# Cross-attention and a mixture of experts: routes spread by DMA from DRAM instead of by TensorE, and a reordered seam

### Which function is being tuned?

```python
x = x + xattn(layernorm(x), ctx, ctx, mask, Wq, Wk, Wv, Wo, bo)      # 16 heads of 64, causal
h = layernorm(x).reshape(-1, 128)                                      # 4096 tokens
shared = (silu(h @ ws_gate) * (h @ ws_up)) @ ws_down                   # 128 -> 64 -> 128
scores = sigmoid(h @ gate_w.T)                                         # 16 experts
w, idx = top_k(scores, 2)
route = zeros(T, 16); route[t, idx] = 2.5 * w / (w.sum(-1) + 1e-20)
g = einsum('th,ehm->etm', h, w_gate)                                   # 16 x (128 -> 64)
u = einsum('th,ehm->etm', h, w_up)
eo = einsum('etm,emh->eth', silu(g) * u, w_down)
x = x + einsum('te,eth->th', route, eo) + shared
```

### What does the change do?

The selection matrix and the eight `spread` matmuls of a quad are gone. The route is turned on PE, copied to 16 rows of SBUF, and stored to a DRAM tensor `routes`; SyncE then loads it, one DMA for each expert with the row repeated over 64 partitions, into a ring of eight SBUF tiles, one for each block, each refilled for the next quad after DVE has used it. DVE multiplies by that tile. The route is no longer split into high and low halves. The second layer norm moves from DVE to ACT (scale and bias) and runs two quads ahead; logits are made in block 0, the choice in blocks 1 to 4, the turn of the routes in block 6, for the next quad. The turned output has its own PSUM bank. All low parts of the last quad are made on POOL. In the last four pairs the layer norm and turn of quad 0, the logits, the choice and the splitting of the expert weights move to earlier places, and half of the last pair's heads are added at its start. The core of the diff:

```diff
-        sel_f = craw_flat.rearrange("p (n r) -> p n r", n=8)
-        sel = pt_lo[:]
-        route_t = pt_hi[:, 0:4, :].rearrange("p n t -> p (n t)")
...
+        ring = keys_flat[:, 0:4096].rearrange("p (n t) -> p n t", n=8)
...
+        x2_f = ctr[:].rearrange("p a t -> p (a t)")
+        xn2_first = keys_flat[:, 3328:3328 + QT].rearrange("p (n d) -> p n d", n=4)
+        xn2 = probs[:, 0].rearrange("p h k -> p (h k)")[:, 0:QT].rearrange("p (n d) -> p n d", n=4)
+        route_t = probs[:, 1].rearrange("p h k -> p (h k)")[0:EXPERTS, 0:QT]
+        x2_bank, route_bank, y_bank = bank[6], bank[5], bank[4]
...
+            def route_ready(quad):
+                sp.wait_ge(route_stored, 16 * (quad + 1))
+
+            def load_spread(quad, n):
+                for a in range(2):
+                    sp.dma_start(ring[a * MID:(a + 1) * MID, n, :],
+                                 routes[bass.ds(quad, 1), 2 * n + a, :].to_broadcast([MID, QT])
+                                 ).then_inc(spread_in[n], 16)
+
+            def store_out(quad):
                 sp.wait_ge(out_made, quad + 1)
                 sp.dma_start(out[:, bass.ds(4 * quad, 4), :], out_sb).then_inc(out_stored, 16)
+
+            def quad_body(quad, first):
+                route_ready(quad + 1)
+                for n in range(8):
+                    if n == 6 and not first:
+                        store_out(quad - 1)
+                    sp.wait_ge(scaled, 8 * quad + n + 1)
+                    load_spread(quad + 1, n)
+
+            sp.wait_ge(ffn_lo_made, 4)
+            route_ready(0)
+            for n in range(8):
+                load_spread(0, n)
+            quad_body(0, True)
+            with sp.Fori(1, QUADS - 1) as quad:
+                quad_body(quad, False)
+            store_out(QUADS - 2)
+            store_out(QUADS - 1)
...
+                    if last and s == 1:
+                        split_ctx(group + 1, 1 - parity, i + parity)
                     if not (last and s == 3):
                         halves = (0,) if late else (0, 1)
                         shift(pair + 1, (s + 1) % 2, halves)
+                        if last and s == 1:
+                            weight_low(0)
+                        if last and s == 2:
+                            weight_low(2)
                         normalise(pair + 1, (s + 1) % 2, halves)
+                        if last and s == 1:
+                            weight_low(1)
...
+            def quad_body(quad, first, ahead):
+                for n in range(BLOCKS):
+                    if n > 0:
+                        hid_low(quad, n - 1)
+                    if n in (3, 4, 5, 6) and first:
+                        deviation2(GROUPS - 7 + n)
+                    if n == BLOCKS - 1:
+                        hid_low(quad, n)
+                        if ahead:
+                            x2_low(quad + 2)
...
+            def gate_up(quad, n, ahead=True):
 
                 hi = x2_hi[:, bass.ds(quad, 1), :].rearrange("p a t -> p (a t)")
                 lo = x2_lo[:, bass.ds(quad, 1), :].rearrange("p a t -> p (a t)")
-                q = n % 2
-                step_no = BLOCKS * quad + n
-
-                if n < BLOCKS - 1:
-                    at_least(pe, prod_made, step_no - 1 if n > 1 else step_no - 2)
-                if isinstance(quad, int) and quad == 0 and n == 0:
-                    pe.wait_ge(r_lo_made, 4 * PAIRS - 3)
                 if n == BLOCKS - 1:
-                    at_least(pe, hid_made, 8 * quad + n - 1)
-                    three(spread_bank[q][:], wg_hi[:, n, :], wg_lo[:, n, :], hi, lo).then_inc(gate_done, 1)
+                    if ahead:
+                        pe.wait_ge(route_copied, quad + 2)
+                    three(route_bank[:], wg_hi[:, n, :], wg_lo[:, n, :], hi, lo).then_inc(gate_done, 1)
                     return
+                q, bank_free = n % 2, BLOCKS * quad + (n - 1 if n >= 2 else n - 2)
+                if n == 0:
+                    pe.wait_ge(x2_lo_made, quad + 1)
+                at_least(pe, silu_made, bank_free if n != 1 else BLOCKS * quad - 1)
                 three(gate_bank[q][:], wg_hi[:, n, :], wg_lo[:, n, :], hi, lo).then_inc(gate_done, 1)
-                at_least(pe, hid_made, 8 * quad + n - 1)
-                three(up_bank[q][:], wu_hi[:, n, :], wu_lo[:, n, :], hi, lo)
-
-            def spread(quad, n):
-
-                q = n % 2
-                if n == 0:
-                    pe.wait_ge(route_copied, quad + 1)
-                    pe.wait_ge(sel_made, 1)
-                    at_least(pe, prod_made, BLOCKS * quad)
-                nc.tensor.matmul(spread_bank[q][:], sel[:, n, :], route_t, start=True, stop=True
-                                 ).then_inc(up_done, 1)
+                at_least(pe, prod_made, bank_free if n != 1 else BLOCKS * quad - 1)
+                three(up_bank[q][:], wu_hi[:, n, :], wu_lo[:, n, :], hi, lo).then_inc(up_done, 1)
...
+            def turn_y(quad):
+                pe.wait_ge(y_copied, quad + 1)
+                at_least(pe, out_made, quad)
+                for k in range(4):
+                    ins = nc.tensor.transpose(y_bank[:, k * P:(k + 1) * P], y_t[:, k * P:(k + 1) * P], ident[:])
+                ins.then_inc(y_turned, 1)
+
+            def quad_body(quad, first, ahead):
                 for n in range(BLOCKS):
-                    if n == 0:
-                        pe.wait_ge(x2_lo_made, quad + 1)
+                    gate_up(quad, n, ahead > 0)
+                    if first and n == 0:
+                        pe.wait_ge(r_lo_made, 4 * PAIRS)
+                        pe.wait_ge(attn_copied, GROUPS - 1)
+                        pe.wait_ge(x2_made, GROUPS - 1)
+                        add_heads(1, range(HEADS // 2))
+                        turn_route(0, route_bank)
+                        add_heads(1, range(HEADS // 2, HEADS))
+                    if n == 0 and ahead >= 1:
+                        logits(quad + 1, x2_bank)
                     if first and n == 1:
-                        spread(quad, n)
-                        continue_first(quad)
-                        continue
-                    up(quad, n)
-                    if first and n == 0:
-                        rest_of_attention()
-                        up(quad, 1)
-                        turn_route(0, score_bank[0])
-                    elif n == 0:
-                        turn_route(quad, misc)
-                    elif n < BLOCKS - 1:
-                        spread(quad, n)
+                        pe.wait_ge(x2_made, GROUPS - 1)
+                        turn_attn(GROUPS - 1, acc[:, GT:2 * GT])
                     if n >= LAG:
                         down(quad, n - LAG)
                     elif not first:
                         down(quad - 1, BLOCKS - LAG + n)
-                    if n == 0:
-                        spread(quad, n)
-                    if n == 1 and not last:
-                        turn_x2(quad + 1, misc)
-                    if n == 2 and not last:
-                        logits(quad + 1, misc)
+                    if n == 6 and ahead >= 1:
+                        turn_route(quad + 1, route_bank)
                     if n == 5 and not first:
-                        turn_y(quad - 1, last)
-
-            def continue_first(quad):
-
-                pe.wait_ge(x2_made, GROUPS - 1)
-                turn_x2(quad + 1, misc)
-                turn_attn(GROUPS - 1, acc[:, GT:2 * GT])
-
-            def turn_y(quad, last):
-                pe.wait_ge(y_copied, quad + 1)
-                if not last:
-                    pe.wait_ge(logit_made, quad + 3)
-                for k in range(4):
-                    ins = nc.tensor.transpose(misc[:, k * P:(k + 1) * P], y_t[:, k * P:(k + 1) * P], ident[:])
-                ins.then_inc(y_turned, 1)
+                        turn_y(quad - 1)
+                    if n == 7 and ahead == 2:
+                        pe.wait_ge(logit_made, quad + 2)
+                        turn_x2(quad + 2, x2_bank, xn2)
...
+            def layer_norm2(quad, into):
+                act.wait_ge(rstd2_made, 2 * quad + 2)
+                if not isinstance(quad, int) or quad >= 2:
+                    act.wait_ge(x2t_done, quad)
+                for k in range(4):
+                    last = nc.scalar.activation(into[:, k, :],
+                                                xall[:, bass.ds(4 * quad + k, 1), :].rearrange("p a d -> p (a d)"),
+                                                ACT.Identity,
+                                                bias=shift2[:, bass.ds(4 * quad + k, 1), :].rearrange("p a b -> p (a b)"),
+                                                scale=rstd2[:, bass.ds(4 * quad + k, 1), :].rearrange("p a b -> p (a b)"))
+                last.then_inc(xn2_made, 1)
...
+            def route_out(quad):
                 act.wait_ge(route_turned, quad + 1)
-                copy(route_t, src[:]).then_inc(route_copied, 1)
```

(240 more changed lines are left out.)

85 lines of the change are left out of this document (31 added, 54 removed).

### What did one profiled run look like?

One profiled execution on the slowest core, in us unless ns is written; L12 is line 12 of the kernel. 1 busy time (PEld: TensorE's weight loads), 2 busy tenths in 40 slices (PEclk: granted clock), 3 DMA queues, 4 the chain that ended last, 5 costly groups with the idle time before them and its releaser, 6 DMA issues.

```text
span 562.0 us, 11119 instructions
## 1 busy us (share of the span) xinstructions
PE 529.4 (94%) x3388; PEld 420.3 (75%) x3388; DVE 454.1 (81%) x1062; ACT 327.0 (58%) x599; POOL 319.0 (57%) x314
## 2 busy tenths in 40 slices
PE   7989999999999999999999984898999999999996
PEld 4767787887887887877878854786878777787774
DVE  5699887887888878878878888669797797977865
ACT  2657666666656756756666654534645546455463
POOL 2646657647647656656666644635645556455551
PEclk9999999999999999999999998799999999999999
DMA  8041011011001101101100300000000000000001
GB/s 256 18 149 38 2 38 39 6 33 37 17 20 37 32 5 37 37 0 37 37 0 28 119 1 1 1 1 1 0 20 0 19 19 0 19 0 19 19 0 39
DMA packets 10502, 16.62 MB, mean 30 GB/s; under 512 B 1714, under 2 KB 5874, under 8 KB 10354
## 3 DMA queue, kind: packets, MB, share of 16 engines
q1 hardware_dynamic: 9840, 15.05, 8.5%
q10 hardware_dynamic: 642, 1.32, 0.7%
HBM read 14.27 MB, written 2.10 MB: 29 GB/s over the span
## 4 chain that ended last, share of the span: by engine, by line
PE 70%; DVE 17%; issue 6%; ACT 3%; POOL 2%; DVEq 1%; DMA 1%; ACTq 0%; POOLq 0%
PE bank L438 14%; PE bank L440 14%; PE bank L439 14%; PE bank L479 9%; PE bank L499 8%; PE bank L488 5%; DVE keys L1216 4%; PE bank L691 2%; DVE picked L1193 1%; DVE r_lo L938 1%; PE bank L529 1%; PE bank L537 1%; DVE craw L1228 1%; DVE marked L1188 1%; PE bank L459 1%
## 5 line engine op out<-in xcount | busy, mean ns | idle before, releaser
L412 POOL TENSOR_TENSOR r_lo<-keys,r_hi 128x512 fp32r<-128x512 f32 (+1 forms) x69 | 89.4, 1300 | 85.4 <-ACT r_hi L767 85.4
L938 DVE TENSOR_TENSOR r_lo<-bank,r_hi 128x512 fp32r<-128x512 f32 x128 | 79.4, 682 | 35.3 <-ACT r_hi L767 35.3
L767 ACT ACTIVATE r_hi<-bank 128x512 fp32r<-128x512 f32 (+1 forms) x136 | 70.8, 602 | 63.0 <-PE bank L499 53.3
L342 POOL TENSOR_TENSOR probs<-probs,inv 128x512 f32<-128x512 f32 x62 | 64.5, 1061 | 74.8 <-DVE inv L1035 74.8
L334 POOL TENSOR_TENSOR probs<-probs,row_max 128x512 f32<-128x512 f32 x62 | 64.8, 1045 | 49.2 <-DVE row_max L1019 49.2
L438 PE MATMUL bank<-ct_hi,m_hi 128*128 128x256 f32 x256 | 76.3, 298 | 0.7 <-POOL ct_lo L315 0.7
L767 ACT ACTIVATE keys<-bank 128x512 f32<-128x512 f32 x128 | 72.7, 591 | 6.8 <-PE bank L440 4.8
L438 PE MATMUL bank<-r_hi,b_hi 128*128 128x256 f32 x256 | 73.8, 288 | 0.0
L439 PE MATMUL bank<-r_hi,b_lo 128*128 128x256 f32 x256 | 73.3, 286 | 0.0
L440 PE MATMUL bank<-r_lo,b_hi 128*128 128x256 f32 x256 | 73.1, 286 | 0.0
L440 PE MATMUL bank<-ct_lo,m_hi 128*128 128x256 f32 x256 | 72.5, 283 | 0.0
(11 more groups left out here) (139 smaller groups left out, 1284.7 us busy)
## 6 DMA issues: line engine op xcount, KB each, us to landing
craw<-in_ctx SPq DMA_DIRECT2D x32, 128.0 KB, 2.8
ctr<-in_ctx_t SPq DMA_DIRECT2D x16, 128.0 KB, 2.3
xt<-in_x_t SPq DMA_DIRECT2D x16, 128.0 KB, 2.4
out_x<-craw SPq DMA_DIRECT2D x8, 256.0 KB, 2.0
xall<-in_x SPq DMA_DIRECT2D x1, 1536.0 KB, 7.1
keys<-in_w_gate SPq DMA_DIRECT2D x1, 576.0 KB, 3.4
keys<-in_wk ACTq DMA_DIRECT2D x2, 256.0 KB, 4.7
keys<-in_wq SPq DMA_DIRECT2D x2, 256.0 KB, 4.1
```

Source lines behind the costliest of these rows:

```text
L342: nc.gpsimd.tensor_tensor(part, part, inv[:, 8 * half:8 * half + 8].unsqueeze(2).to_broadcast([P, 8, SEQ]), ALU.mult).then_inc(probs_made, 1)
L412: nc.gpsimd.tensor_tensor(hid_lo[0:rows, at], hid[0:rows, at], hid_hi[0:rows, at], ALU.subtract).then_inc(hid_lo_made, 1)
L767: copy = lambda dst, src: nc.scalar.activation(dst, src, ACT.Copy)
L938: sub = lambda dst, a, b: nc.vector.tensor_tensor(dst, a, b, ALU.subtract)
```

### How long did it take before?

| | before |
|---|---|
| time, median of 3 (us) | 565.16 (564.74 to 565.24) |
| profiled execution (us) | 563.87 |
| span in the profile (us) | 562.0 |
| PE busy | 529.4 (94%) |
| DVE busy | 454.1 (81%) |
| ACT busy | 327.0 (58%) |
| POOL busy | 319.0 (57%) |

### Did it help?

Slower: a run takes 0.94% more time than it did.

The changed kernel takes 570.44 us (median of 8, 567.54 to 571.71) beside 565.17 us of the kernel before (median of 8): ratio 1.0094, 95% interval 1.0077 to 1.0111. It is slower by 5.3 us, where 546 us was forecast. The profiled execution took 570.49 us, its span is 568.6 us; PE is busy 526.3 us of it, 3.1 us less than before, DVE 467.1 us, 13.0 us more.

A forecast was written before the change was run, and what follows sets the result against it. The prediction took PE to set the pace in the expert stage. From 565 us it took off 16 for the quads and 5 for the seam and added 2 given back: 546 us, range 537 to 556.

The forecast's parts named there:

- DVE, relieved of the layer norm and of splitting the routes, stays below PE: Expert stage: DVE loses four normalising steps (1.83 us) and the route splitting, falling to about 17 us per quad.
- PE's clock as full: Expert stage: PE taken as busy 23.88 of 25 us at full clock, setting the pace.
- The spread matmuls: Expert stage: removing eight matmuls of 0.23 us each takes 1.84 us per quad directly off PE's path.
- PE's idle time: Expert stage: turning the routes six blocks earlier removes most of PE's 1.1 us idle per 25 us.
- The seam: Between attention and experts: earlier normalisation and two weight splits moved ahead give about 5 us.
- 2 to be given back: Last low parts on POOL instead of DVE, and first quad waiting for routes from DRAM: together 2 us lost.
- The DMA traffic: Expert stage: routes travel through DRAM twice, 2.8 us per 128 KB transfer; tight, but lateness partly absorbed by three blocks' lag.
- the way named to about 730 us: Sixteen broadcast transfers per quad land one after another, 45 us a quad; strongest way to slower, which had chance 0.05.
- 16 were booked: Expert stage: about seven undisturbed quads save 2.6 us each, 18 us, taken as 16 because of the DRAM trips.

### Why was the prediction wrong?

**The main cause.** The prediction said that DVE, relieved of the layer norm and of splitting the routes, stays below PE, so that a quad falls from 23.5 to 20.9 us. It put DVE at about 17 us a quad, with its multiplies at the durations of before, and overlooked that moving the route's factor from PSUM into an SBUF ring gives the second multiply of each block two SBUF inputs. Such a multiply stands still while POOL subtracts (the collision): its mean rose from 691 to 1342 ns, it ends 0.55 us after POOL's subtraction ends, and the blocks are paced by that step, ACT's copy and POOL's subtraction one after the other, 2.57 us a block where three such blocks follow one another. DVE is busy 21.2 us a quad and a quad takes 25.16 us. With the first product kept in PSUM, so that the multiply has one SBUF input, it takes 0.69 us again, DVE is busy 16.1 us a quad, a quad takes 21.84 us, and the kernel 548.52 us instead of 570.44. The reverse holds as well: the kernel before with only that factor read from SBUF takes 572.28 us instead of 565.27.

The Trainium skill's page "SBUF — State Buffer", section "Who interferes with whom", states the same rule: a VectorE instruction with two SBUF inputs contends with a GpSimd instruction that reads SBUF, and whichever issues first holds the shared port for its whole length. The traces agree: the multiply took 0.69 us without POOL beside it or with a PSUM input, it ended 0.55 us past POOL's end where POOL began first, and POOL took 1.80 instead of 1.29 us where the multiply began first.

**The clock is a second cost.** The prediction took PE's clock as full in the expert stage. With the blocks paced by DVE and POOL, PE waits, 2.4 us in one piece before the logits of each quad (12.1 us in five waits for the copy of x2 on ACT, which is late because it queues behind a high half that waits for DVE's step), and behind four of these five PE's clock falls to 1.2 GHz. The end of one such wait, and the window behind it with a granted clock of 0.50:

```profile
441.10 1.61 PE L554 MATMUL bank<-gw_t,ctr 128*128 128x16 f32 x8 [2.41 <-ACT ctr L769]
```

```profile
443.00:447.00 4.00, 4.00 (x11) 3.04 (x11) 2.39 (x2) 1.11 (x2) 1.85 (x3) 0.50 0.59 195
```

Windows of the changed kernel from one quad's first product to the next:

```profile
392.28:416.61 24.33, 21.20 (x100) 16.37 (x99) 20.47 (x42) 13.68 (x28) 13.33 (x11) 1.00 0.26 87
416.61:441.75 25.14, 22.57 (x99) 17.61 (x98) 21.33 (x42) 14.03 (x28) 12.80 (x10) 0.93 0.30 95
441.75:468.49 26.74, 24.15 (x101) 18.95 (x100) 21.68 (x42) 13.91 (x28) 12.79 (x10) 0.88 0.28 90
468.49:493.94 25.45, 22.56 (x100) 17.68 (x99) 21.37 (x42) 13.90 (x28) 12.78 (x10) 0.93 0.30 95
493.94:518.10 24.16, 20.79 (x99) 16.34 (x98) 21.05 (x43) 13.51 (x28) 13.29 (x10) 1.00 0.30 98
```

Quads at full clock take 24.2 and 24.3 us, those with a lower one 25.1 to 26.7. Of the 3.3 us by which a quad is longer than with the product in PSUM (25.16 against 21.84), about 2.4 belong to the step that waits for POOL and about 0.9 to the clock; this is an estimate, from the mean of the two quads at full clock, 24.25 us. That the fall follows from the waits is inferred and not shown: behind the wait that ends at 493.29 us the clock stayed full. What speaks for it is that with the product in PSUM no wait of PE is longer than 1.0 us from 405 us on and the clock is 1.00, and that in the kernel before with the factor in SBUF, where the multiply is held up too but PE waits 1.5 us at most, it is 1.00 from 405 to 530 us.

**The spread matmuls: right.** Eight matmuls of 0.23 us, 1.84 us a quad, were to leave the path. With the product in PSUM a quad is 23.50 - 21.84 = 1.66 us shorter than before, while PE's waits are as long as before.

**PE's idle time: wrong.** Most of PE's wait for the turned routes (1.1 us a quad) was to go, since the turn was said to move six blocks ahead; it moves three, from block 0 of a quad to block 6 of the quad before. The wait went, but with the product in PSUM PE has new waits of the same size, 5.6 us in five quads: for the copy of x2 ahead of the logits (3.2 us) and for the bank of the product (2.4 us). So the quad reached without the collision is 21.8 and not 20.9 us.

**The seam: about right in sum, its parts not shown.** About 5 us were to come from the seam between attention and experts, and 2 to be given back there and at the tail, 3 in all; quad 1 begins 3.4 us earlier than before. DVE chooses the first experts 6.0 us earlier (356.61 instead of 362.56 us), but the first routes come late, as foreseen. The chain of waits of the changed kernel:

```profile
360.97 1.61 DMA routes<-probs
...
363.18 3.10 DMA keys<-routes
```

With 0.6 us of issue between the two the way through DRAM takes 5.3 us once. It costs less than that. With the product in PSUM quad 1 begins 4.4 us earlier than before, and with the loads gone too only 1.0 more, 5.4. Even then PE idles 5.4 of the 18 us from 362 us on, as in the changed kernel, while DVE waits for PE and ACT. These starts contain what quad 0 gained as well, and no kernel had the moves at the seam alone, so what each of them is worth stays open.

**The DMA traffic: right.** The 128 loads do not run one after the other, which was the way named to about 730 us. They land 2.9 us after issue, 16 of them in a quad of 25.16 us, and with all of them taken away the kernel still takes 568.98 us; once the collision is gone they cost 4.1 us (548.52 against 544.41 us).

So what was forecast for PE was there, but smaller, and it shows only with the collision removed. That kernel took 548.52 us, within the range of 537 to 556. Its span is 16.4 us shorter than before: 4.4 us by the first product of quad 1, and 12.0 behind it, where 16 were booked. In the kernel as changed this was outweighed by a wait that the prediction did not list.

### What carries over to other kernels?

When a tile moves from PSUM to SBUF, look at every VectorE instruction that reads it: if the other input is in SBUF as well and GpSimd works at the same time, cost it as GpSimd's remaining time plus about its own (here 0.55 us), not as its old duration alone. If two elementwise steps follow one another, the intermediate may stay in the PSUM bank that fed the first, which here was worth 22 us and took no further instruction. Busy sums hide such a step, since DVE counts as busy while it stands still (467.1 us here, 431.8 with the product in PSUM, for the same instructions); a mean that grew for the same shape, and ends at a fixed distance after another engine's, shows it.

### What did the runs show of the hardware?

- A 128x512 float32 multiply on DVE with both inputs in SBUF took 0.69 us alone and up to 2.82 us beside two of POOL's subtractions in a row, 1.28 and 1.27 us; with one input in PSUM it took 0.69 us in the middle of one. Where POOL began first, DVE stood still and POOL kept its 1.27 to 1.30 us; where DVE began first, POOL took 1.80.
- The kernel before had a little of it already: one step of its choice of experts (128x64, two SBUF inputs) took 1289 ns on average between 405 and 530 us, and 0.19 us at the seam of the changed kernel, where POOL is idle.
- The new place of the weight splits on POOL hits attention too: a subtraction of DVE with both inputs in SBUF that had taken 0.69 us takes 3.08 us at 330.61 us, beside POOL's 2.63 us.
- The changed kernel scatters more, 567.54 to 571.71 us with granted clocks of 0.979 to 0.967, where the kernel before stays within 564.2 to 565.28. That is not the collision's alone: with the product in PSUM four executions took 547.47 to 551.06 us, at 0.991 to 0.979.
